# Gathers that start before the dense layer is done, and additions spaced 1.6 rounds a group, in an embedding-bag kernel on 8 cores

**Profile.** The page is one execution under the profiler, slowest core; times in us unless marked ns, Lnnn a source line. Parts: engine busy times, 40 slices in busy tenths (PEclk is TensorE's granted clock), DMA queues, the critical chain, the costliest instruction groups (busy, mean ns, idle before and its releaser), DMA issues.

```text
span 768.6 us, 14769 instructions; the slowest of 8 cores (761.9 to 768.6 us)
## 1 busy us (share of the span) xinstructions
PE 609.4 (79%) x5728; PEld 495.4 (64%) x5728; DVE 630.4 (82%) x451; ACT 633.3 (82%) x473; POOL 557.1 (72%) x313
## 2 busy tenths in 40 slices
PE   2889788875898868879777897787887688899981
PEld 2577676755677656567556766566676666766870
DVE  8899998956999679979679978788994899899731
ACT  3999998865899978879778997798896599989930
POOL 4388888888888888888888888888888888700000
PEclk9999999977999999989999999799997799999997
DMA  5264453352443434444243442434335344344320
GB/s 151 65 213 139 115 176 100 114 150 82 154 136 119 151 94 141 133 125 149 82 124 121 163 149 73 120 116 154 133 111 147 89 148 137 123 133 135 111 72 0
DMA packets 30657, 95.12 MB, mean 124 GB/s; under 512 B 8069, under 2 KB 9949, under 8 KB 30590
## 3 DMA queue, kind: packets, MB, share of 16 engines
q1 hardware_dynamic: 19118, 82.48, 32.5%
q0 software_dynamic: 9648, 10.00, 6.8%
q10 hardware_dynamic: 1824, 1.71, 0.9%
HBM read 94.16 MB, written 0.00 MB: 123 GB/s over the span
## 4 chain that ended last, share of the span: by engine, by line
POOL 58%; issue 17%; PE 10%; DVE 5%; ACT 5%; DMA 3%; DVEq 0%; ACTq 0%; POOLq 0%
POOL rows_in L368 58%; PE acc L407 4%; DMA rows_in<-tables,bag_idx_sb 3%; ACT counts L548 3%; PE slots L385 3%; DVE hot_high L592 2%; PE hidden L452 1%; PE acc L411 1%; ACT planes L518 1%; DVE hot_low L611 1%; DVE planes L618 1%; DVE hot_low L592 1%; PE hidden L422 1%; ACT feat_t L529 0%; DVE hot_low L635 0%
## 5 line engine op out<-in xcount | busy, mean ns | idle before, releaser
L368 POOL DMA_INDIRECT rows_in<-tables,bag_idx_sb x300 | 548.3, 1828 | 109.6 <-issue 89.9
L548 ACT ACTIVATE counts<-slots 128x1568 fp32r<-128x1568 uint8 x368 | 525.0, 1512 | 98.4 <-PE slots L385 97.1
L407 PE MATMUL acc<-counts,planes 128*128 128x256 f32 x1932 | 318.3, 308 | 1.4 <-DVE planes L618 0.7
L385 PE MATMUL slots<-hot_low,hot_high 115*128 115x98 bf16 x2944 | 211.4, 218 | 112.0 <-DVE hot_low L611 83.1
L385 PEld LDWEIGHTS slots<-hot_low,hot_high 115*128 115x128 bf16 x2944 | 162.7, 103 | 189.8 <-issue 174.7
L407 PEld LDWEIGHTS acc<-counts,planes 128*128 128x128 f32 x1932 | 267.4, 204 | 4.1 <-issue 3.9
L592 DVE TENSOR_TENSOR hot_high<-iota,high 114x4096 bf16<-114x4096 uint16 x92 | 210.2, 2284 | 0.0
L592 DVE TENSOR_TENSOR hot_low<-iota,low 114x3136 bf16<-114x3136 uint16 x92 | 164.4, 1787 | 5.9 <-PE slots L385 5.3
L618 DVE TENSOR_TENSOR planes<-raw,planes 128x1792 fp32r<-128x1792 f32 x69 | 139.8, 2025 | 16.7 <-ACT planes L518 14.6
L518 ACT ACTIVATE planes<-raw 128x1792 fp32r<-128x1792 f32 x69 | 118.8, 1722 | 5.1 <-PE acc L407 4.6
L611 DVE TENSOR_SCALAR hot_low<-hot_low 50x3136 bf16<-50x3136 bf16 x92 | 90.0, 978 | 9.8
(11 more groups left out here) (32 smaller groups left out, 47.7 us busy)
## 6 DMA issues: line engine op xcount, KB each, us to landing
raw<-tables SPq DMA_DIRECT2D x69, 896.0 KB, 4.9
raw<-tables SPq DMA_DIRECT2D x23, 448.0 KB, 5.2
w<-ow_counted SPq DMA_DIRECT2D x23, 256.0 KB, 3.2
rows_in<-tables,bag_idx_sb POOLq DMA_INDIRECT x300
idx<-pair_idx SPq DMA_DIRECT2D x12, 114.0 KB
raw<-dw_t ACTq DMA_DIRECT2D x1, 768.0 KB, 8.9
w<-ow_gathered SPq DMA_DIRECT2D x6, 128.0 KB, 3.0
w<-dense_t ACTq DMA_DIRECT2D x1, 512.0 KB, 5.8
```

The source lines that it names most:

```text
L368: pool.indirect_dma_start(rows_in[:, m % GROUP_RING, j * D:(j + 1) * D], None, all_rows, bass.IndirectOffsetOnAxis(ap=bag_idx[:, n:n + 1], ...
L385: last = pe.matmul(slots[:, step % SLOTS, i * STRIDE:i * STRIDE + LOW], hot_high[0:K1, r % HOTS, pair // 2, :, pair % 2], hot_low[0:K1, r ...
L407: mm = pe.matmul(acc[:, 0:NB], planes[:, split % RING, first + r, :, :].rearrange("p s d -> p (s d)").bitcast(F32R), counted_row(t, a, r). ...
L548: act.activation(stored(t, k).bitcast(F32R).rearrange("p a r (i s) -> p a r i s", s=2), src, ACT.Copy) \
```

**Starting point.**

| | before |
|---|---|
| time, median of 3 runs | 775.63 us (771.47 to 796.87) |
| profiled execution: own time, span of the slowest core | 770.15 us, 768.6 us |
| VectorE (DVE) busy | 630.4 us, 82% |
| ScalarE (ACT) busy | 633.3 us, 82% |
| TensorE (PE) busy, its weight loads (PEld) | 609.4 us, 79%; 495.4 us, 64% |
| GpSimd (POOL) busy | 557.1 us, 72% |
| gathers (L368), 300 | 548.3 us busy, the first at 30.1 us, the last at 667.3 us |
| additions (L633), 54 | 26.5 us busy |
| mean granted clock of TensorE on the cores | 0.92 to 0.94 |

**Task.**

```python
# 26 tables of 12500 x 64, batch 2048, bags of 50; dense 2048 x 512
def _mlp(x, w1, b1, w2, b2):
    h = jax.nn.relu(x @ w1.T + b1)
    return jax.nn.relu(h @ w2.T + b2)
dense_x = _mlp(dense_features, d_w1, d_b1, d_w2, d_b2)        # 512 -> 512 -> 64
pooled = jax.vmap(lambda tbl, idx: jnp.take(tbl, idx, axis=0).sum(axis=1))(emb_tables, sparse_features)
B = dense_features.shape[0]
emb_x = jnp.transpose(pooled, (1, 0, 2)).reshape(B, -1)
features = jnp.concatenate([dense_x, emb_x], axis=1)          # 27 x 64 features
logits = _mlp(features, o_w1, o_b1, o_w2, o_b2)               # -> 512 -> 1
```

**Change tried.** The last quarter of the first dense weights moves from the ring of the gathers to a slot of the table pieces (the second), whose load now waits for the fourth dense product; the gathers no longer wait for it. The additions no longer stand at rounds 7 to 83: group number G (0 to 59) is added at round (8 (G + 1) + 4) // 5, rounds 4 to 96. The four that fall on rounds 92 to 96, past the last round (91), are made after VectorE's last take_rest. The last unit is turned half way through the last table's row blocks and copied just ahead of the last sums.

```diff
--- before.py
+++ after.py
@@ -80,13 +80,13 @@
 DENSE_LAST = DENSE_FIRST + 9
 FIRST_HIDDEN = DENSE_LAST + 8
 DENSE_RAW = 2
+LAST_DENSE_RAW = 1
 
 GATHERS = GATHERED * UNITS
 GROUP = 5
 GROUPS = BAG // GROUP
 GROUP_RING = 3
 ADDS = GROUPS - 1
-ADD_FIRST = 7
 TURN_STEP = 2
 W_RING = 2
 assert LOW == ROW_BLOCKS * ROW_BLOCK and NB % P == 0 and 2 * D == P \
@@ -127,12 +127,14 @@
 
 def unit_step(g):
 
-    return ROUND_CHUNKS * (add_round(ADDS * (g + 1) - 1) + 1)
+    return min(ROUND_CHUNKS * (add_round(ADDS * (g + 1) - 1) + 1), COUNTED_STEPS + ROW_BLOCKS // 2)
 
 
 def add_round(n):
 
-    return ADD_FIRST + n * (COUNTED_STEPS // ROUND_CHUNKS - 2 * ADD_FIRST) // (GATHERS * ADDS)
+
+    group = GROUPS * (n // ADDS) + n % ADDS + 1
+    return (8 * (group + 1) + 4) // 5
 
 
 def schedule():
@@ -241,7 +243,7 @@
         x_t = w1[:, :, :].rearrange("p a o -> p (a o)").rearrange("p (b n) -> p b n", b=4)
         late_rows = raw[:, DENSE_RAW, :, :].rearrange("p l d -> p (l d)")
         dw1 = [late_rows[:, b * DI:(b + 1) * DI] for b in range(3)] + \
-            [rows_in[:, :, :].rearrange("p r d -> p (r d)")[:, 0:DI]]
+            [raw[:, LAST_DENSE_RAW, :, :].rearrange("p l d -> p (l d)")[:, 0:DI]]
         dw2 = late_rows[:, 3 * DI:3 * DI + 4 * D].rearrange("p (b o) -> p b o", b=4)
         dense_hid = [feat_t[:, 0, :], feat_t[:, 1, :], w_ends[:, 0:NB], w_ends[:, NB:2 * NB]]
 
@@ -292,6 +294,8 @@
                     sp.wait_ge(piece_split, SPLITS * t + q + 1)
                 elif m == DENSE_RAW:
                     sp.wait_ge(dense_product, 5)
+                elif m == LAST_DENSE_RAW:
+                    sp.wait_ge(dense_product, 4)
                 sp.dma_start(raw[:, m % RAWS, 0:rows, :],
                              tables[m // PIECES].rearrange("(p l) d -> p l d", l=LOW)[:, first:first + rows, :]) \
                   .then_inc(piece_loaded[m % RAWS], 16)
@@ -358,7 +362,6 @@
             pool.tensor_tensor(bag_idx[:, :], bag_idx[:, :], base, ALU.add).then_inc(rows_ready, 1)
             pool.wait_ge(rows_ready, 1)
             all_rows = tables.rearrange("t v d -> (t v) d")
-            pool.wait_ge(dense_product, 4)
             for m in range(GATHERS * GROUPS):
                 if m >= GROUP_RING:
                     g, k = divmod(m - GROUP_RING, GROUPS)
@@ -564,6 +567,7 @@
                         copy_gathered(g)
             for n in range(pieces, NS * SPLITS):
                 round_piece(n)
+            copy_gathered(GATHERS - 1)
             copy_sums(NS - 1)
 
         @block.vector
@@ -660,6 +664,8 @@
                     adds += 1
             for n in range(pieces, NS * SPLITS):
                 take_rest(n)
+            for n in range(adds, GATHERS * ADDS):
+                add_group(n // ADDS, n % ADDS + 1)
 
 
             dve.wait_ge(last_w_loaded, 16 * 2)
```

**Effect.** Run time went down by 5.5%.

| | before | after |
|---|---|---|
| time, median of 4 executions | 774.44 us (771.47 to 796.87) | 731.33 us (728.33 to 732.74) |
| ratio, 95% interval | | 0.9447 [0.9385, 0.9508] |
| profiled execution: own time, span of the slowest core | 770.15, 768.6 us | 730.93, 729.4 us |
| end of VectorE's rounds, median of 8 cores | 724.2 us | 664.7 us |
| VectorE's waits for gathers up to there, median of 8 cores | 78.8 us | 26.5 us |

The kernel became 5.5% faster. Each ratio is taken over fast executions alone, without those in which the cores of one die ran longer at a lower clock; the medians and ranges are of all executions.

The account below looks back on a forecast made before the run. The prediction took the gathers, paced by VectorE, to bound the rounds: rounds' end 670, tail 44 + 9 gives 723, second piece 2 gives 725, measured time above the span 4 gives 729 us, 80% within 710 to 749.

Parts of the forecast that it names:

- the gathers bound the rounds: Between 30 and 670 us GpSimd's 300 gathers, issued one after another, set the pace; VectorE waits 81.9 us for their data.
- a gather's pace hangs on VectorE: In the rounds, a gather takes 1.25 us with issue beside an idle VectorE, 2.41 us beside one that hardly idles.
- 2.41 us for each gather: Gather time beside a busy VectorE, from eight gathers in 19.25 us; 11.1 us of work a group then covers 4.6 gathers.
- 28 us of waiting: VectorE's waits for gathers left over 57 groups, 0.5 us a group, in the place of 82 us.
- 670 was predicted: End of VectorE's rounds, about 3 + 92 x 6.95 + 28 = 670 us, 55 us earlier than 725.
- the early start lets the first additions come at round 4: At the start of the rounds, gathers starting at 12 us instead of 30 allow the first additions at round 4.
- the tail grow by 9 us: After the rounds, late additions, five last gathers (6.3 us), landing (2) and the turn (2) add about 9 us to 44.
- above the span, not 4: At the end of the sum, 4 us were added for a measured time above the span, 725 to 729 us.
- the second piece's late load: Loading the second table piece only after the fourth dense product costs 0 to 3 us; 2 were counted.
- slower case: TensorE without pauses gets a lower clock, 0.72 instead of 0.93: 609 us become 787, about 800 in all; slower 0.02.

**Why the prediction was right.**

**The main cause.** Before, VectorE stood 78.8 us (median of the cores) waiting for gathers, and with it TensorE and ScalarE, because a group was asked for each 1.3 rounds, faster than GpSimd could issue its five gathers beside a busy VectorE. After, a group is asked for each 1.6 rounds, and the waits are 26.5 us. These 52 us fewer are most of the 59.5 us by which the rounds end earlier (664.7 for 724.2 us); 12 us of them are given back in a longer tail, the time from the end of VectorE's rounds to the end of the span. With the new spacing and the late additions, but without the early start, the kernel took 744.42 us (ratio 0.9599 [0.9539, 0.9659]); with the early start alone it took 775.04 us (0.9992 [0.9961, 1.0023]), no gain; with both 731.33.

**The prediction said that the gathers bound the rounds.** Right, and shown without the change: the old kernel with VectorE's subtraction of a table piece written as three instructions instead of one took 725.61 us against 775.74. Its waits for gathers were 11.4 us, with the same gathers and additions and more work for VectorE.

**It said that a gather's pace hangs on VectorE.** Right in size, 1.21 us a gather beside an idle VectorE and about 2.4 beside a busy one, but coarse in the mechanism. The prediction took 2.41 us for each gather that VectorE's work covers, as if the pace went by VectorE's busy time. The runs showed that a gather is held to the end of the two-input instruction (tensor_tensor) that it starts in, and then needs 0.82 us; if a tensor_scalar runs at that time, the gather ends 0.13 us after it. This gives the end of 295 of 300 gathers within some 0.06 us. So the pace goes by the number of VectorE's instructions. The 2.41 us served here because the change left the mix of instructions in a round alone. For the subtraction in three, where VectorE was busy 9 us more and the mean gather fell from 1828 to 1628 ns, it would have forecast next to no gain.

**It expected 28 us of waiting to be left.** Measured 26.5 (23 to 29 over the cores). The rounds ended at 664.7 us (666.6 on the slowest core) where 670 was predicted, 672 with the second piece.

**It said that the early start lets the first additions come at round 4.** Right: without it the first addition waits 10.3 us, and the kernel takes 744.42 instead of 731.33 us, 13 us more. It is worth this only together with the early additions. Alone it filled the ring of three at 43.9 us and GpSimd stood 16.7 us; the 16th gather started at 60.61 us, where it had started at 60.06.

**It let the tail grow by 9 us.** That was too little: it grew by 12 (52.6 for 40.7, medians of the cores), and to 62.8 us on the slowest core, where the prediction's sum had 53. The parts were there: from 696.45 to 703.79 us for five gathers and their landing, TensorE idle for 8.04 us, 2.37 for the turn. What the prediction did not have are late count copies on ScalarE, behind waits of 4.02 and 4.58 us on that core. Putting all additions within the rounds instead (1.48 rounds a group) took 748.16 us: tail 10 us shorter, waits 27 us longer, rounds 33 us later.

**How near it came is in part luck.** On the slowest core the rounds ended 5 us before the predicted 672, the tail was 10 us longer, and the measured time lay 2 us above the span, not 4. These misses partly cancelled, and so 729 us stood beside 731.33.

**It gave the second piece's late load 0 to 3 us.** Not told apart; VectorE's waits for ScalarE's planes up to 60 us were 1.8 us before and 1.1 after, so no cost shows there.

**Its slower case was a lower clock for a TensorE without pauses.** It went the other way: from 60 to 660 us, TensorE was busy 487 us at a granted clock of 0.93 before and 520 us at 0.97 after, that is, nearly all of the time at the upper of its two levels (2.4 GHz), and more of it than before. The 0.72 that this case assumed stands in no run. How much of the gain the 11.5 us less of TensorE work carried was not isolated; that ScalarE and VectorE were busy 567 and 560 of those 600 us leaves it little room, which is an argument and not a measurement.

**What stays open.** The cause of ScalarE's waits for an unnamed releaser, up to 8 us each, which come and go between cores and executions. Before, two cores had 27 and 29 us of them and spanned 765.0 and 763.7 us, no more than the rest (761.9 to 768.6): ScalarE waited 66 and 68 us for TensorE there, where the cores with none had 94 to 99. After, two cores had 8.5 us of them in the tail, and their tails were 62 and 63 us where the other six had 51 to 58; that the waits made the tails longer is likely, but was not tested.

**What to carry to other kernels.**

When a producer engine is late, look at how much it delivers per unit of the consumer's work, not at its busy share: here the consumer's own instructions hold the producer, so widening the spacing of the requests from 1.3 to 1.6 rounds removed two thirds of the waits, though the mean gather became no shorter (1828 ns before, 1947 after). A head start only pays if the ring's first release moves with it: alone it gained nothing here. Requests pushed past the end of the main loop are cheap as long as the longer tail costs less (10 us against the kernel with all additions within the rounds) than the wider spacing takes away (27 us of waits, and rounds that end 33 us earlier).

**What was not expected of the hardware.**

An indirect gather of GpSimd is held to the end of the tensor_tensor that VectorE is in, and needs 0.82 us more, some 2.5 us in all for what takes 0.94 us alone. Hence writing one 2.03 us instruction of VectorE as three (0.76, 0.82 and 0.76 us) made the kernel 50 us faster, more than the 43 us of the change studied here. And the granted clock of TensorE from 60 to 660 us was 0.93 before and 0.97 after, when its pauses became fewer.
